# Planning the full tiles from earlier counts, on another engine, and spreading the last step's routing over three tiles

**Profiler page.** How to read it: one execution, slowest core, us unless ns; L and a number is a source line. 1 busy time by engine, 2 the same in 40 slices (tenths; PEclk the granted TensorE clock), 3 DMA queues, 4 the chain that set the end, 5 groups by cost and what they waited for, 6 DMA issues and landing times.

```text
span 842.6 us, 21475 instructions
## 1 busy us (share of the span) xinstructions
PE 813.4 (97%) x6076; PEld 757.2 (90%) x6076; DVE 676.5 (80%) x2995; ACT 465.8 (55%) x1044; POOL 641.0 (76%) x762
## 2 busy tenths in 40 slices
PE   6999999999999999999999779999999999999994
PEld 6999999999999999999999757888888888888884
DVE  4687888788888888888788878788878887888783
ACT  2334444443344345335434357888788878887883
POOL 0168878887888788778877778888877787778776
PEclk8999999999999999999999899999999999999998
DMA  7535545454444534543541544678787877878771
GB/s 227 174 132 171 188 160 169 148 187 171 151 156 178 180 142 160 204 153 141 195 172 36 149 112 133 218 256 297 238 295 261 295 260 270 289 261 286 250 284 33
DMA packets 69121, 163.94 MB, mean 195 GB/s; under 512 B 10381, under 2 KB 44681, under 8 KB 55746
## 3 DMA queue, kind: packets, MB, share of 16 engines
q1 hardware_dynamic: 55398, 136.67, 47.7%
q0 software_dynamic: 12960, 26.26, 9.5%
q10 hardware_dynamic: 704, 0.40, 0.2%
HBM read 77.48 MB, written 28.84 MB: 126 GB/s over the span
## 4 chain that ended last, share of the span: by engine, by line
PE 94%; DVE 2%; DMA 1%; issue 1%; ACT 1%; POOL 1%; SPq 0%; POOLq 0%; DVEq 0%; ACTq 0%
PE ps_h L517 21%; PE ps_oo L539 6%; PE ps_bu L600 6%; PE ps_oo L542 5%; PE ps_oo L541 5%; PE ps_h L518 5%; PE ps_oo L653 5%; PE ps_oo L650 5%; PE ps_oo L651 5%; PE ps_bu L605 3%; PE ps_rank L682 3%; PE ps_h L673 3%; PE ps_ut L575 3%; PE ps_bu L653 2%; PE ps_bu L651 2%; PE ps_bu L650 2%
## 5 line engine op out<-in xcount | busy, mean ns | idle before, releaser
L1522 POOL DMA_INDIRECT out<-xm,place_i x208 | 249.0, 1197 | 63.3 <-issue 50.5
L1357 POOL DMA_INDIRECT lists<-rows,dest x197 | 198.5, 1008 | 55.5 <-issue 46.3
L789 ACT ACTIVATE u_b<-h_b,nmr,rs 128x128 f32<-128x128 f32 x197 | 81.3, 482 | 251.2 <-DVE nmr L1182 251.2
L517 PE MATMUL ps_h<-wm,xm 128*128 128x128 f32 x1568 | 209.2, 277 | 4.4 <-DMA wt<-pos 4.4
L517 PEld LDWEIGHTS ps_h<-wm,xm 128*128 128x128 f32 x1568 | 193.2, 193 | 4.6 <-issue 4.6
L1315 DVE TENSOR_TENSOR hidden<-xm,hidden 128x512 fp32r<-128x512 f32 x156 | 103.7, 692 | 59.7 <-ACT xm L863 59.7
L1341 POOL TENSOR_TENSOR rows<-ve,half_t 128x8 f32<-128x8 f32 (+1 forms) x50 | 82.1, 1642 | 4.2
L518 PE MATMUL ps_h<-wt,xt 81*128 81x128 f32 x392 | 76.3, 276 | 0.0
L653 PE MATMUL ps_oo<-hidden,w_t 128*128 128x512 f32 x176 | 70.2, 399 | 1.0 <-DVE hidden L1315 0.9
L650 PE MATMUL ps_oo<-hidden,w_t 128*128 128x512 f32 x176 | 69.9, 397 | 0.0
L651 PE MATMUL ps_oo<-hidden,w_t 128*128 128x512 f32 x176 | 69.5, 395 | 0.0
(11 more groups left out here) (283 smaller groups left out, 2185.9 us busy)
## 6 DMA issues: line engine op xcount, KB each, us to landing
w_t<-w_all SPq DMA_DIRECT2D x55, 1024.0 KB, 4.8
xm<-x_main SPq DMA_DIRECT2D x49, 1024.0 KB
xm<-lists SPq DMA_DIRECT2D x44, 264.0 KB, 5.8
xt<-x_tail SPq DMA_DIRECT2D x49, 152.0 KB
out<-xm,place_i POOLq DMA_INDIRECT x208
lists<-rows,dest POOLq DMA_INDIRECT x197, 3.5
raw<-w SPq DMA_DIRECT2D x12, 256.0 KB, 6.1
xm<-lists SPq DMA_DIRECT2D x16, 132.0 KB
```

The source lines that it names most:

```text
L517: pe.matmul(ps_h[:, rows_t], xm[:, XSLOT[q], c, rows_t], wm[:, c, :], start=(c == 0), stop=False)
L789: last = act.activation(u_b[:, t, :], h_b[:, XSLOT[slot(q, 1)], t, :], ACT.Identity, bias=nmr1[:, t:t + 1], scale=rs1[:, t:t + 1])
L1357: pool.indirect_dma_start(out=lists, out_offset=bass.IndirectOffsetOnAxis(ap=dest[:, qs, t:t + 1], axis=0), in_=rows[:, qs, t, R_H:R_H + L ...
L1522: pool.indirect_dma_start(out=out, out_offset=bass.IndirectOffsetOnAxis(ap=place_i[:, v, j:j + 1], axis=0), in_=res[:, v, j, :], in_offset ...
```

**Starting point.**

| | before |
|---|---|
| median of 3 runs | 844.66 us (843.96 to 848.07) |
| the profiled execution's own time | 844.43 us |
| its span in the trace | 842.6 us |
| PE busy | 813.4 us (97%) |
| PEld busy | 757.2 us (90%) |
| DVE busy | 676.5 us (80%) |
| POOL busy | 641.0 us (76%) |
| ACT busy | 465.8 us (55%) |
| share of PE in the chain that ended last | 94% |
| mean granted clock of TensorE | 0.986 |
| loads of weights, SBUF to SBUF, 1024 KB each | 55 |

**Computes.**

```python
h = tok(x, W, b, token, pos)                    # (128, 197, 128)
h = h + s5(layernorm(h), lambda, B, C, D, step) # scan over the 197 tokens
x2 = layernorm(h)
raw = x2 @ w_gating                             # 6 experts
probs = softmax(raw)
idx1 = argmax(probs); gate1 = max(probs)
gate2 = max(probs without idx1)
gate1 = gate1 / (gate1 + gate2 + 1e-9)
# each token with its expert idx1 only (the capacity holds all 197)
xn = layernorm(x2) * gamma
hidden = gelu(xn @ w1[idx1])                    # 128 -> 512
out = h + gate1 * (hidden @ w2[idx1])           # 512 -> 128
```

**Change tried.** The number of full tiles is taken from what is certainly counted after step 44 instead of at the end: 39 full tiles and 13 pairs, 52 in all as before. VectorE plans all full tiles (their list rows and their experts) in three parts, at the ends of steps 47, 48 and 49, and no longer picks a fullest expert in step 50. Every full tile loads its own weights, the first six too. The pairs are tile 14 and every third tile after it, up to tile 50; GpSimd plans the halves from the final counts after it has stored tile 2. The routing of the last step leaves the drain and is done in pieces between VectorE's operations of tiles 0, 1 and 2; its exponential is a power of e on GpSimd instead of an activation on ScalarE. The matmuls that rank the last step's tokens move behind the second chunk of tile 0's second layer. The rows that fill up the lists' ends are written when tile 3's turn comes in the queue.

```diff
 FIRST = 2 * V
-EARLY = V
-NF = (NTOK - E * (TILE - 1) + TILE - 1) // TILE
+LOOK = 44
+SEEN = B * (1 + TQ * LOOK)
+NF = (SEEN - E * (TILE - 1) + TILE - 1) // TILE
 NH = (NTOK - NF * TILE + E * (HALF - 1)) // HALF
-PAIR_V = 2
-PAIR_FROM = FIRST + PAIR_V
+PAIR_R = V // 2
+PAIR_V = (2, 5)
+PAIR_FROM = FIRST + PAIR_V[0]
 NP = NH // 2
 NT = NF + NP
-LAST_PAIR = PAIR_FROM + V * (NP - 1)
-assert NH % 2 == 0 and NF - PAIR_FROM == (NP - 2) * (V - 1) and LAST_PAIR == NT - 1 + V - 1
+assert NH % 2 == 0 and PAIR_FROM + PAIR_R * (NP - 1) == NT - 2
...
         def paired(k, v):
 
-            return k >= PAIR_FROM and v == PAIR_V or k == NT - 1 if isinstance(k, int) else v == PAIR_V
-
-        def plan_at(k):
-            return LAST_PAIR if isinstance(k, int) and k == NT - 1 else k
-
-        def weight_slot(k, v):
-            return 2 if isinstance(k, int) and k < EARLY else v % 3
-
-        def other_slot(k):
-
-            return 1 if isinstance(k, int) and k == NT - 1 else 3
+            return v in PAIR_V and not (isinstance(k, int) and k < PAIR_FROM)
...
-            sp.wait_ge(early_ready, 1)
+            sp.wait_ge(plan_ready, 1)
             sp.wait_ge(w_low, E)
...
+                sp.wait_ge(listed[q], 16 * TQ * ((LOOK - 1 - q) // U + 1) + (16 if q == U - 1 else 0))
+            for k in range(3):
+                load_rows(k, 0, TJ, start_of(k, 0))
+                if k < 2:
+                    load_weights(k, weights_of(k, 0)).then_inc(w_tile_landed[k], 16)
...
+                if fixed and k == 3:
+                    fill()
+                if fixed and k == PAIR_FROM - 3:
+
+                    sp.wait_ge(halves_ready, 1)
                     sp.wait_ge(filled, 16 * (E + 1))
...
-                    load_weights(weight_slot(k + 2, vw), w_from).then_inc(w_tile_landed[vw], 16)
-                if not (fixed and k + 2 >= NT) and paired(k + 2, (v + 2) % V):
-                    w_other = weights_of(k + 2, 1)
-                    if fixed and k + 2 == NT - 1:
-                        sp.wait_ge(down_done, (NT - 2) * FC)
-                        load_weights(other_slot(k + 2), w_other).then_inc(last_pair_landed, 16)
-                    else:
-                        load_weights(other_slot(k + 2), w_other).then_inc(pair_landed, 16)
+                    load_weights(vw % 3, w_from).then_inc(w_tile_landed[vw], 16)
+                    if paired(k + 2, vw):
+                        load_weights(3, weights_of(k + 2, 1)).then_inc(pair_landed, 16)
...
-                if not (isinstance(k, int) and k < EARLY):
-                    pe.wait_ge(w_tile_landed[v], g * 16)
-                elif k == 0:
-                    pe.wait_ge(early_landed, 16)
-                if isinstance(k, int) and k == NT - 1:
-                    pe.wait_ge(last_pair_landed, 16)
-                elif paired(k, v):
-                    pe.wait_ge(pair_landed, g * 16 - 16 * (FIRST // V - 1))
+                pe.wait_ge(w_tile_landed[v], g * 16 + 16)
+                if paired(k, v):
+                    pe.wait_ge(pair_landed, pairs_upto(v, g) * 16)
...
                 if fixed and k == 0:
-                    ranks(NQ + 3)
                     pe.wait_ge(row_added, NQ + 1)
...
                 for c in range(FC):
 
+                    if fixed and k == 0 and c == 2:
+                        ranks(NQ + 3)
...
             turned_high(0, 0)
-            step(NQ + 3, (NQ + 2) % U)
             act.activation(warm[:], zeros[:, 0:1], ACT.Gelu)
...
+            def plan_counts():
+
+                dve.wait_ge(base_ready, LOOK + 1)
+                link_plan(tt(count[:], base[0:1, 0, :], cst0[:, C_BASE:C_BASE + E], ALU.subtract))
+                link_plan(dve.tensor_scalar(rounded[:, 0], count[:], 1.0 / TILE, 0.5 / TILE - 0.5, ALU.mult, ALU.add))
+                link_plan(dve.tensor_scalar(rounded[:, 1], rounded[:, 0], 12582912.0, None, ALU.add))
+                link_plan(dve.tensor_scalar(rounded[:, 2], rounded[:, 1], -12582912.0, None, ALU.add))
+
+            def plan_passed():
+
+                link_plan(dve.tensor_tensor_scan(prefix[:, 4:4 + E], one_e[:], rounded[:, 2], 0.0, ALU.mult, ALU.add))
+                link_plan(dve.scalar_tensor_tensor(out=first_e[:, 0:E], in0=prefix[:, 3:3 + E], scalar=-float(TILE),
+                                                   in1=cst0[:, C_BASE:C_BASE + E], op0=ALU.mult, op1=ALU.add))
+                link_plan(tt(jump[:], first_e[:, 1:E + 1], first_e[:, 0:E], ALU.subtract))
+                link_plan(tt(passed[:, 0], over_tiles(cst0[:, C_K:C_K + NF + 1]), each_tile(prefix[:, 4:4 + E]), ALU.is_ge))
+                link_plan(tt(passed[:, 1], passed[:, 0], each_tile(jump[:]), ALU.mult))
+
+            def plan_tiles():
+
+                link_plan(dve.tensor_reduce(sums[:, 0], passed[:, 0], AX, ALU.add))
+                link_plan(dve.tensor_reduce(sums[:, 1], passed[:, 1], AX, ALU.add))
+                link_plan(tt(sums[:, 2], sums[:, 1], cst0[:, C_GRID:C_GRID + NF + 1], ALU.add))
+                expert, first, own = sums[:, 0], sums[:, 2], first_e[:, 0:1]
+                later = slice(PAIR_FROM, NF + 1)
+                dve.tensor_scalar(start_i[:, 0, 0:PAIR_FROM], first[:, 0:PAIR_FROM], own, None, ALU.add)
+                dve.tensor_scalar(weights_i[:, 0, 0:PAIR_FROM], expert[:, 0:PAIR_FROM], float(4 * FF), None, ALU.mult)
+                dve.tensor_scalar(between(start_i), first[:, later].rearrange("o (i r) -> o i r", r=PAIR_R - 1), own, None,
+                                  ALU.add)
+                dve.tensor_scalar(between(weights_i), expert[:, later].rearrange("o (i r) -> o i r", r=PAIR_R - 1),
+                                  float(4 * FF), None, ALU.mult).then_inc(plan_ready, 1)
...
-                if isinstance(m, int) and m == NQ + 3:
-                    r_top()
-                    r_below()
-                    r_key()
-                    r_keytop()
-                    r_chosen()
-                    turned_low(0, 0)
-                    normalise(1, 1, 0, range(TJ))
-                    r_shift()
-                    r_scaled()
-                else:
-                    for f in late:
-                        f()
+                for f in late:
+                    f()
...
+                if m == LOOK + 3:
+                    plan_counts()
+                if m == LOOK + 4:
+                    plan_passed()
+                if m == LOOK + 5:
+                    plan_tiles()
...
+            def last_stats():
+                dve.wait_ge(row_added, last_k)
+                for t in range(TQ):
+                    last = dve.bn_stats(st2[:, t, :], last_rows[:, t, R_H:PROD])
+                last.then_inc(stats2_parts, 1)
+
+            def last_moments():
+                dve.wait_ge(stats2_parts, last_k)
+                dve.sem_inc(dve_passed, 1)
+                for t in range(TQ):
+                    last = dve.bn_aggr(mv2[:, t, :], st2[:, t, :])
+                last.then_inc(moments2, 1)
+
+            def last_top():
+                dve.tensor_reduce(top[:], last_rows[:, :, 0:E], AX, ALU.max).then_inc(top_ready, 1)
+                dve.wait_ge(top_ready, last_k)
+                tt(below[:], last_rows[:, :, 0:E], bc_e(top[:], TQ), ALU.subtract).then_inc(below_ready, 1)
+
+            def last_choice():
+                dve.wait_ge(below_ready, last_k)
+                dve.scalar_tensor_tensor(out=key[:], in0=below[:], scalar=0.0, in1=tie_weight, op0=ALU.is_equal,
+                                         op1=ALU.mult).then_inc(key_ready, 1)
...
+                dve.wait_ge(rank_ready, last_k - 1)
+                tt(chosen[:, 0:TQ, :], key[:], bc_e(key_top[:], TQ), ALU.is_equal).then_inc(chosen_ready, 1)
+
+            def last_places():
+                dve.wait_ge(rank_ready, last_k)
+                dve.wait_ge(base_ready, last_k - 1)
+                tt(place[:], ps_rank[:, 0:TQ * E].rearrange("p (t e) -> p t e", e=E),
+                   base[:, 0, :].rearrange("p (o e) -> p o e", o=1).broadcast_to([128, TQ, E]), ALU.add)\
+                    .then_inc(place_ready, 1)
...
+                dve.tensor_copy(base_i[:], base[0:1, 0, :]).then_inc(ends_ready, 1)
+
+            def last_shift():
+                dve.wait_ge(rs2_ready, last_k)
...
+                dve.wait_ge(below_ready, last_k)
+                tt(scaled[:], below[:], bc_e(last_rows[:, :, R_GRS], TQ), ALU.mult).then_inc(scaled_ready, 1)
+                dve.wait_ge(scaled_ready, last_k)
+                dve.tensor_scalar(scaled[:], scaled[:], -85.0, None, ALU.max).then_inc(last_scaled, 1)
+
+            def last_gates():
+                dve.wait_ge(last_exp, 1)
+                dve.tensor_reduce(exp_sum[:], expd[:], AX, ALU.add).then_inc(sum_ready, 1)
+                dve.scalar_tensor_tensor(out=others[:], in0=chosen[:, 0:TQ, :], scalar=0.0, in1=expd[:],
+                                         op0=ALU.is_equal, op1=ALU.mult).then_inc(others_ready, 1)
...
```

(220 more changed lines are left out.)

31 lines of the change are left out of this document (9 added, 22 removed).

**Outcome.** The edit hardly moved the run time (+0.27%).

| | before | after |
|---|---|---|
| median | 844.85 us (841.31 to 848.87, 20 runs) | 847.42 us (845.32 to 850.05, 20 runs) |
| ratio to before | 1 | 1.0027 (95% interval 1.0015 to 1.0040) |
| the profiled execution's own time | 844.43 us | 847.3 us |
| its span in the trace | 842.6 us | 845.5 us |
| chain that ended last, by engine | PE 94% | PE 88%, POOL 4%, DVE 4% |

A forecast was written before the change was run, and what follows sets the result against it. Both stages were taken as bound by TensorE, only the hand-over not. 844.7 - 3 (waits regained) - 1 (clock) + 0.7 (plan) + 0.6 (pairs) gave 842.0 us, with 838.5 to 847.0 us holding it 8 times in 10.

The forecast's parts named there:

- the step that said GpSimd's planning was off the path and stays off it: GpSimd's planning, off the path before, was claimed to stay off it after the change; no time in the sum.
- The drain: At the hand-over, TensorE's waits of 3.20 and 0.95 us in tile 0 go: at most 4.15 us back.
- new waits in tiles 0 to 2: VectorE's 5 us of routing exceeds its slack there, giving back 1 to 1.5 us and leaving some 3 us.
- the clock's term: At the hand-over, TensorE's clock may not fall in the shorter gap: 1 us gained.
- The plan on VectorE: Sixteen small operations at the ends of steps 47 to 49, less the fullest-expert choice: 0.7 us lost.
- The pairs: Five more pairs, each tile about 0.1 us longer because of its 256-column matmuls: 0.6 us lost.
- The strongest way to the other side: Weight loads 0.8 us late at each of 13 pairs: near 852 us; slower by over 0.5% given chance 0.13.
- The tail: The kernel's end was claimed to stay the same, with no time in the sum.

**Why the prediction was wrong.**

It forecast 842.0 us (838.5 to 847.0 us), 2.7 us faster than the 844.7 us it started from; the kernel took 847.42 us against 844.85 us.

- **Main cause: the step that said GpSimd's planning was off the path and stays off it,** and so gave it no term in the sum. It was off the path by about 1 us only (an estimate from the traces). The change made GpSimd wait 6.5 us for gates that VectorE now computes at the end of tile 2. With that GpSimd finished planning the halves at 549.85 us instead of 546.08 us, and only behind that planning does it report that an early tile's stores have landed and its result buffer is free. The shorter drain meanwhile made VectorE ask for that buffer 2 us earlier (at 546.17 us instead of 548.20 us). VectorE waited 4.90 us in tile 8, TensorE 4.48 us, and with the slower clock behind it tile 8 cost 6.3 us more than a tile does. With the last scatter moved behind the stores of the first two tiles, and nothing else, the wait went and the kernel took 841.35 us. In the kernel before, 4.2 us of useless work on GpSimd brought the same wait, and 847.65 us against 844.56 us.
- **The drain** was forecast at 4.15 us of waits regained and 1 us for the clock, less 1 to 1.5 us of new waits in tiles 0 to 2. From tile 0's first matmul to the turning of tile 2, 27.59 us became 23.45 us: 4.1 us, about what was said in sum, but not by those terms. Of the waits 3.4 us came back (0.79 us remains of the 3.20 us). The clock fell again in tile 0: the last matmuls of its first layer still start 0.43 us apart. That the clock's term was possible is seen in the kernel with the scatter moved, where it did not fall in the profiled run and tile 0 took 1.5 us less. VectorE's routing cost little: no wait of TensorE is listed in tiles 1 and 2, and only tile 1 took 0.2 us longer than a tile does. And 0.7 us came from tile 2, which took 7.13 us before and 6.45 us after, in no term of the forecast; its cause was not tested.
- **The plan on VectorE** was sized at 0.7 us lost, with the fullest-expert choice that goes taken off. It was 2.2 us. The linked operations took 0.8, 1.4 and 1.5 us at the ends of steps 47, 48 and 49. Between VectorE's choices of an expert these three steps took 1.0, 0.9 and 0.8 us longer than before (the last against the step that had held the fullest-expert choice), and 0.5 us came back by tile 0's first matmul. Doing 2.2 us of these operations twice cost 2.15 us at tile 0 and 1.7 us in the end.
- **The pairs** were sized at about 0.1 us a tile, 0.6 us for five more. The rows it read (0.12 us for 256 columns, 0.23 us for 512) give 0.01 us for each of 24 products in a tile, so 0.24 us, or 1.2 us for five: the sum was not carried through. Nothing is seen of either: the difference between the traces stays between 3.9 and 4.2 us from tile 8 to tile 50, and twelve tiles with four pairs took 77.66 us where twelve with two took 77.68 us.
- **The strongest way to the other side** was late loads of weights, with the DMA share at about 87%. The share rose to 0.86, and no wait of TensorE names a load. The kernel did end on the other side, by another way, which was not among the rivals.
- **The tail** was said to stay the same. In the two traces it became 1.1 us shorter. The last tile's results were ready from 831.87 us before and its last store began at 839.22 us, 7.35 us later; in the changed kernel, at 835.89 and 841.97 us, it is 6.08 us. The cause stays open, and the change need not be it: the distance was 6.10 us with the stall in tile 8 removed, so it does not take the stall, and 6.06 us in the kernel before with the useless work on GpSimd.

Put together, by the two traces: +2.3 (plan, with 0.1 us that the run started later), -4.1 (tiles 0 to 2), -0.3 (a small wait of the kernel before at tile 7, and drift), +6.3 (GpSimd's lateness), -0.2 (drift) and -1.1 (tail) make +2.9 us.

**What to carry to other kernels.**

An engine that is in none of the listed waits may still be a microsecond from being the bound: before calling it off the path, follow its queue to the next moment when another engine needs something from it (here a free buffer six tiles on), and write down the margin. When a piece of work is moved later to shorten one engine's path, look at whoever waits for its result in order: here an in-order queue put the twelve stores of three tiles behind one scatter that was not ready, eight of them ready before it, and moving that scatter behind two of the tiles' stores turned 0.27% slower into 0.39% faster. And small linked operations on an engine that is 87% busy (VectorE, 440 to 470 us of the kernel before) cost nearly their full length where the next step already waits for that engine.

**What the runs showed of the hardware that was not expected.**

A power of two 128x24 tensors took 4.2 to 4.6 us on GpSimd where an addition of the same shape took 0.60 us. A wait of 4.48 us cost 6.3 us: TensorE came back at a granted clock of 0.53 for 3.5 us. Two waits of 0.8 us each, ahead of tile 0, were followed by a granted clock of 0.54 in the changed kernel and of 1.00 in the kernel with the scatter moved, so the length of the waits alone did not tell whether the clock falls. And DMA at a share of 0.97 and 331 GB/s over 19 us left TensorE without a wait (busy 19.30 of 19.30 us, with the scatter moved), with the weights asked for two tiles ahead.
